# Attention stage of a transformer layer: values in blocks of four heads, and a new order of the blocks on TensorE

### What does this kernel compute?

```python
h = emb_table[x] + pe
qkv = (layernorm(h) @ Wqkv + bqkv)                     # 16 heads of 16
# blocks of 128 queries see the block before, their own and the one after
scores = einsum('bhnqd,bhnkd->bhnqk', qb, kwin) / sqrt(256)
mask = (abs(kpos - qpos) <= 128) & (kpos >= 0) & (kpos < 2048)
attn = softmax(where(mask, scores, -1e30), axis=-1)
out = einsum('bhnqk,bhnkd->bhnqd', attn, vwin)
h = h + out @ Wout + bout
x2 = layernorm(h)
gate = softmax(x2 @ Wg + bg); top 2 of 8, rescaled to sum 1
h = h + sum over the 2 experts e of w_e * (gelu(x2 @ W1[e] + b1[e]) @ W2[e] + b2[e])
```

### What was edited?

The values are multiplied for two pairs of heads in one block: 12 matmuls in f32, in which the output moves round the four groups of 32 partitions, and each finished block is counted once (4 a tile, not 8). A pair's turn on TensorE is now: the scores of one head, the transposed scores, the scores of the other head, and at most a few blocks of other work. The maxima are transposed into bank 7, no longer into bank 0 that the scores use. The chain from the outputs through normalising, transposing and projection to the residual is put into the tile right behind (the projection was two tiles behind). Waits that guard bank 7 are set to match. The drain is the same body with the parts that have no tile left out, over four more turns, where it was written out by hand. GpSimd's small pieces move to other pairs too.

```diff
+QUADS = H // 4
...
+DRAIN = 4
...
-            for t in range(TILES):
-                step(t // RING, t % RING, t)
-
-        def known(t, n):
-
-            return not isinstance(t, int) or 0 <= t + n < TILES
+            for t in range(TILES + DRAIN):
+                step(t)
...
-                wait(sp, s_pv, (t - RING) * PAIRS + PAIRS)
+                wait(sp, s_pv, (t - RING) * QUADS + QUADS)
...
-                wait(sp, s_pv, (t - 1) * PAIRS)
+                wait(sp, s_pv, (t - 1) * QUADS)
...
+            def exponent(t, p):
+                wait(act, s_pt, t * PAIRS + p + 1)
+                wait(act, s_pv, t * QUADS + p // 2 - 1)
+                a_.activation(probs[:, p % 4, :, :, :].rearrange("p j a t -> p (j a t)"),
+                              flat_pt(p), ACT.Exp, scale=SCALE).then_inc(s_exp, 1)
+
+            def body(t):
                 for p in range(PAIRS):
-                    if p == 0 and known(t, -2):
-                        att_copy(t - 2)
+                    if p == 2 and known(t, -1):
+                        out_copy(t - 1)
+                    if p == 4 and known(t, -3):
+                        x_copy(t - 3)
                     if p == 6 and known(t, -1):
+                        att_copy(t - 1)
+                    if known(t):
+                        exponent(t, p)
+                    if p == 3 and known(t, -1):
                         att_hi(t - 1)
-                    wait(act, s_pt, t * PAIRS + p + 1)
-                    wait(act, s_pv, t * PAIRS + p - 3)
-                    a_.activation(probs[:, p % 4, :, :, :].rearrange("p j a t -> p (j a t)"),
-                                  flat_pt(p), ACT.Exp, scale=SCALE).then_inc(s_exp, 1)
-                    if p == 1 and known(t, -1):
-                        out_copy(t - 1)
-                    if p == 2 and known(t, -3):
-                        x_copy(t - 3)
-                    if p == 4 and known(t, -3):
+                    if p == 5 and known(t, -3):
                         gate_exp(t - 3)
-                    if p == 5 and known(t, -2):
-                        x_hi(*ahead(i, u, -2), t - 2)
+                    if p == 7 and known(t, -2):
+                        x_hi(*tile(t, -2))
...
-                v_.tensor_scalar(mT[:], psum[0:H, 0, 0:P], -1.0, -60000.0, ALU.mult, ALU.max).then_inc(s_mT, 1)
+                v_.tensor_scalar(mT[:], psum[0:H, 7, P:2 * P], -1.0, -60000.0, ALU.mult, ALU.max).then_inc(s_mT, 1)
...
-                wait(dve, s_xlo, t)
...
+            def step(t):
+                for p in range(PAIRS):
                     if known(t, 2):
-                        maxima(*ahead(i, u, 2), t + 2, s)
+                        maxima(*tile(t, 2), 2 * p)
+                        maxima(*tile(t, 2), 2 * p + 1)
+                    if known(t, -1):
+                        if p == 2:
+                            normalise(t - 1)
+                        if p == 4:
+                            att_lo(t - 1)
+                        if p == 7:
+                            residual(*tile(t, -1))
                     if known(t, -2):
-                        at = ahead(i, u, -2)
-                        if s == 1:
-                            residual(*at, t - 2)
-                        if s in (2, 3, 4):
-                            statistics(at[1], t - 2, s - 2)
-                    if known(t, -4) and s in (4, 5, 6):
-                        for n in ((0, 1), (2, 3), (4,))[s - 4]:
-                            place(*ahead(i, u, -4), t - 4, n)
-                    if known(t, -2):
-                        if s == 9:
-                            norm2(at[1], t - 2)
+                        if p == 0:
+                            statistics(*tile(t, -2)[1:], 0)
+                        if p == 1:
+                            statistics(*tile(t, -2)[1:], 1)
+                            statistics(*tile(t, -2)[1:], 2)
+                        if p == 6:
+                            norm2(*tile(t, -2)[1:])
+                    if p == 1 and known(t, 1):
+                        wait(dve, s_mrow[t % RING], (t // RING + 1) * 16)
+                        negate_max(t + 1)
+                    if known(t, -4):
+                        if p == 0:
+                            for n in (9, 10, 11):
+                                route(*tile(t, -4), n)
+                        for n in ((), (0, 1), (), (2, 3), (4,), (), (), ())[p]:
+                            place(*tile(t, -4), n)
                     if known(t, -3):
-                        if s == 8:
+                        if p == 4:
                             gate_max(t - 3)
-                        if s >= 10:
-                            for n in ((0,), (1,), (2,), (3, 4), (5, 6), (7, 8))[s - 10]:
-                                route(*ahead(i, u, -3), t - 3, n)
-                    if known(t, -1):
-                        if s == 11:
-                            normalise(t - 1)
-                        if s == 13:
-                            att_lo(t - 1)
+                        for n in ((), (), (), (), (), (0, 1, 2), (3, 4), (5, 6, 7, 8))[p]:
+                            route(*tile(t, -3), n)
...
-                    wait(pe, s_mT, t)
                 wait(pe, s_max, t * H + s - 1)
                 nc.tensor.matmul(psum[:, s % 2, 0:3 * P], qz[0:ONES_ROW, u, p, a, :], ks[0:ONES_ROW, u, p, :],
                                  start=True, stop=True).then_inc(s_sc, 1)
 
             def max_transpose(u, t):
                 wait(pe, s_max, t * H + H)
-                nc.tensor.transpose(psum[0:H, 0, 0:P], mx[:, u % 2, :], ident32[:]).then_inc(s_mtr, 1)
+                wait(pe, s_mT, t)
+                wait(pe, s_h2, t - 2)
+                nc.tensor.transpose(psum[0:H, 7, P:2 * P], mx[:, u % 2, :], ident32[:]).then_inc(s_mtr, 1)
 
             def scores_t(i, u, t, p):
 
@@ -1127,28 +1085,30 @@
                                             qz[0:ONES_ROW + 1, u, p, :, :], start=True, stop=True)
                 last.then_inc(s_pt, 1)
 
-            def values(i, u, t, p):
-                if p == 0:
+            def values(i, u, t, q):
+                if q == 0:
                     wait(pe, s_vl[u % 2], (i * 2 + u // 2 + 1) * 16)
                     wait(pe, s_oT, t)
-                wait(pe, s_sel, (t * PAIRS + p + 1) * 2)
+                wait(pe, s_sel, (t * PAIRS + 2 * q + 2) * 2)
                 for j in range(3):
-                    for a in range(2):
-                        s = 2 * p + a
-                        last = nc.tensor.matmul(psum[32 * (s % 4):32 * (s % 4) + VW, 6, (s // 4) * P:(s // 4 + 1) * P],
+                    for n in range(4):
+                        p, a = 2 * q + n // 2, n % 2
+                        last = nc.tensor.matmul(psum[32 * n:32 * n + VW, 6, q * P:(q + 1) * P],
                                                 vs[:, u % 2, j, a * PAIRS + p, :], probs[:, p % 4, j, a, :],
                                                 start=(j == 0), stop=(j == 2), skip_group_check=True)
                 last.then_inc(s_pv, 1)
 
             def out_transpose(t):
                 wait(pe, s_oT, t + 1)
-                wait(pe, s_ge, t - 1)
+                wait(pe, s_mT, min(t + 3, TILES))
+                ranks_read(t - 3)
                 for b in range(4):
                     last = nc.tensor.transpose(psum[:, 7, b * P:(b + 1) * P], oT[:, b * P:(b + 1) * P], ident32[:])
                 last.then_inc(s_otr, 1)
 
             def att_transpose(t):
                 wait(pe, s_alo, t + 1)
+                wait(pe, s_ge, t - 1)
                 for c in range(2 * DC):
                     last = nc.tensor.transpose(psum16[:, 7, c * P:(c + 1) * P], a16[:, c // DC, (c % DC) * P:(c % DC + 1) * P], ident16[:])
                 last.then_inc(s_atr, 1)
@@ -1167,8 +1127,8 @@
 
             def x_transpose(u, t):
                 wait(pe, s_xlo, t + 1)
-                projection_read(t + 1)
-                wait(pe, s_rt, t * ROUTE_STEPS - (ROUTE_STEPS - 14))
+                wait(pe, s_att, min(t + 3, TILES))
+                ranks_read(t - 1)
                 for c in range(2 * DC):
                     last = nc.tensor.transpose(psum16[:, 7, c * P:(c + 1) * P], x2[:, u, c * P:(c + 1) * P], ident16[:])
                 last.then_inc(s_xtr, 1)
@@ -1177,12 +1137,13 @@
                 wait(pe, s_x2T, t + 1)
                 three_pass(psum[:, 7, 0:E], actT, k.wg16, ones3[:, 0:P], bias3[:, KEPT_G:KEPT_G + E]).then_inc(s_gate, 1)
 
-            def projection_read(t):
-
-                wait(pe, s_h2, min(t + 1, TILES) if isinstance(t, int) else t + 1)
+            def ranks_read(t):
+
+                if t >= 0:
+                    wait(pe, s_rt, t * ROUTE_STEPS + 14)
 
             def rank(t):
-                projection_read(t + 2)
+                wait(pe, s_h2, min(t + 3, TILES))
...
-            def step(i, u, t):
+            def step(t):
                 for p in range(PAIRS):
-                    if p == 0:
```

(174 more changed lines are left out.)

### What does the profiler show before the change?

The page is one execution under the profiler, slowest core; times in us unless marked ns, Lnnn a source line. Parts: engine busy times, 40 slices in busy tenths (PEclk is TensorE's granted clock), DMA queues, the critical chain, the costliest instruction groups (busy, mean ns, idle before and its releaser), DMA issues. The chain is left out here.

```text
span 1217.3 us, 31984 instructions
## 1 busy us (share of the span) xinstructions
PE 1048.1 (86%) x9912; PEld 744.2 (61%) x9913; DVE 776.0 (64%) x2701; ACT 541.8 (45%) x967; POOL 646.0 (53%) x928
## 2 busy tenths in 40 slices
PE   0796974999999999999999971599999999999995
PEld 0242430555555555655555650489999899998995
DVE  6676766667888888888888743345554455544452
ACT  2464550455555555555555551333343334433341
POOL 6424241345555665555555662256666666666653
PEclk9978685899999999999999995799999999999998
DMA  6678784344444444445544310233322232222322
GB/s 222 203 239 287 254 287 103 90 94 110 106 105 107 107 114 110 96 113 109 111 104 103 84 45 22 68 38 53 48 46 49 48 52 44 46 48 51 51 45 27
DMA packets 151373, 122.95 MB, mean 101 GB/s; under 512 B 52490, under 2 KB 144906, under 8 KB 151117
## 3 DMA queue, kind: packets, MB, share of 16 engines
q1 hardware_dynamic: 132060, 95.23, 30.0%
q0 software_dynamic: 19200, 26.33, 11.8%
HBM read 84.05 MB, written 37.59 MB: 100 GB/s over the span
## 5 line engine op out<-in xcount | busy, mean ns | idle before, releaser
L902 DVE CUSTOM_DVE_ANT_0 junk<-psum,masks 128x384 bf16<-128x384 f32 x512 | 276.8, 550 | 67.5 <-PE psum L1112 62.0
L863 ACT ACTIVATE probs<-psum 128x768 f32<-128x768 f32 x256 | 207.4, 811 | 210.0 <-PE psum L1126 207.9
L1390 ACT ACTIVATE gel<-psum,b_col 128x256 f32<-128x256 f32 x312 | 131.0, 471 | 254.7 <-PE psum L1527 254.7
L1366 POOL DMA_INDIRECT out<-y,dst_row x78 | 158.0, 2025 | 158.4 <-DVE y L1477 139.6
L798 POOL TENSOR_SCALAR_AFFINE_SELECT probs<-probs 128x256 f32<-128x256 f32 x256 | 107.8, 421 | 230.5 <-ACT probs L863 229.2
L1138 PE MATMUL psum<-probs,vs 128*17 128x128 f32 x3072 | 214.7, 275 | 1.9 <-POOL probs L800 1.4
L1527 PE MATMUL psum<-xT_e,w 128*128 128x256 f16 x1872 | 212.5, 274 | 2.8 <-ACT xT_e L1381 2.8
L1542 PE MATMUL psum<-w,h 128*128 x1872 | 210.6, 273 | 0.0
L1527 PEld LDWEIGHTS psum<-xT_e,w 128*128 x1872 | 183.9, 98 | 25.3 <-issue 3.2
L1112 PE MATMUL psum<-ks,qz 112*128 112x384 f16 x512 | 149.3, 341 | 54.6 <-DMA ks<-valid_row 18.8
L1542 PEld LDWEIGHTS psum<-w,h 128*128 128x128 f16 x1872 | 181.6, 98 | 20.4
(11 more groups left out here) (152 smaller groups left out, 1210.1 us busy)
## 6 DMA issues: line engine op xcount, KB each, us to landing
w_in<-w SPq DMA_DIRECT2D x32, 512.0 KB, 5.4
vs<-v_rows SPq DMA_DIRECT2D x32, 408.0 KB, 4.7
ks<-k_stack SPq DMA_DIRECT2D x64, 192.0 KB
ks<-k_stack SPq DMA_DIRECT2D x64, 96.0 KB
v_rows<-v_t SPq DMA_DIRECT2D x8, 544.0 KB, 4.1
pe_xs<-pe_tab SPq DMA_DIRECT2D x32, 128.0 KB, 4.4
h_rows<-h_t SPq DMA_DIRECT2D x32, 128.0 KB, 4.0
q_stack<-qk SPq DMA_DIRECT2D x32, 128.0 KB, 2.2
```

The source lines that it names most:

```text
L863: a_.activation(probs[:, p % 4, :, :, :].rearrange("p j a t -> p (j a t)"), flat_pt(p), ACT.Exp, scale=SCALE).then_inc(s_exp, 1)
L902: v_.tensor_tensor_reduce(out=junk[:, s % 2, :], in0=psum[:, s % 2, 0:3 * P], in1=masks[:, r, :], scale=1.0, scalar=-3.0e38, op0=ALU.add, ...
L1366: nc.gpsimd.indirect_dma_start(k.out, bass.IndirectOffsetOnAxis(dst_row[:, u, h:h + 1], 0), y[:, u, h, :], None, compute_op=ALU.add).then_ ...
L1390: nc.scalar.activation(gel[:, u % 2, f, :], psum[:, bank, at:at + SLOT], ACT.Gelu_apprx_tanh, bias=k.b1_col[:, bass.ds(e * FC + f, 1)], sc ...
```

### What were the times without the change?

| | before |
|---|---|
| time, median of 3 (us) | 1218.95 (1217.32 to 1220.0) |
| profiled execution (us) | 1219.09 |
| its span (us) | 1217.3 |
| PE busy in the span | 1048.1 (86%) |
| DVE | 776.0 (64%) |
| ACT | 541.8 (45%) |
| POOL | 646.0 (53%) |
| mean granted TensorE clock | 0.935 of full |

### Faster or slower?

Run time went down by 3.5%.

The changed kernel takes 1175.7 us (median; 1173.5 to 1178.4) against 1219.1 us, a ratio of 0.965 (95% interval 0.962 to 0.967): 43 us less. The profiled execution has a span of 1174.4 us, PE busy 960.7 us (82%), DVE 784.2 (67%), ACT 540.4, POOL 645.9, mean granted clock 0.918.

A forecast was written before the change was run, and what follows sets the result against it. TensorE was taken to bound the attention stage. Savings without fourfold overlap gave 14.2 us a tile, 45 us in all, 1175 us; with it VectorE's floor gave 13.3 or more, about 1147; forecast 1165 us, between 1140 and 1200.

The forecast's parts named there:

- Pace before: Attention stage: TensorE sets the pace, busy 46.9 of 50 us; a tile takes about 15.6 us, VectorE needing about 12.7.
- No wait for the negated maxima: Scores on TensorE: maxima moved to bank 7 end the wait for VectorE's negation, about 0.65 us a tile.
- the open branch: Values on TensorE: if four heads really run at once, 24 records take some 0.75 us instead of 1.54, saving 2.5 us or more a tile.
- smaller term: Values on TensorE: four blocks instead of eight mean fewer changes between whole-array and 17-column work, 0.7 to 0.8 us a tile.
- Transposed scores between the two scores: Order of a pair on TensorE: shortens waits for the bank that VectorE reads, a few tenths of a us.
- Next limit: Attention stage with fourfold overlap: TensorE needs about 11.5 us, VectorE's 12.7 becomes the floor; waits keep a tile at 13.3 or more.
- a branch that was too fast, 1147 us: Whole kernel if four heads overlap in the values: a tile at 13.3 us or more, so about 1147 us.
- one, 1175 us: Whole kernel without the fourfold overlap: a tile falls to about 14.2 us, 45 us in all, so 1175 us.
- Start and drain stay as long: First and last turns: about as long as before, since the last tile's dependent chain is the same.
- The strongest way to the other side: Outputs-to-residual chain: late copies hold the exponents behind them, a microsecond more a tile, 1235 us; slower given 0.10.

### Why was the prediction right in its range and wrong in some of its steps?

The forecast was 1165 us, 1140 to 1200, faster; 1175.7 us were measured. The direction and the range held. The main cause of the gain is that the attention stage was bound by TensorE (46.9 of 50 us busy), and the change takes work and waits off it: with the values in four blocks alone, everything else as before, the kernel took 1196.2 us, which is 24 of the 43 us. The other 19 us belong to the rest of the change together, the other bank for the maxima, the shorter chain and the new drain, which were not taken apart; the new order of a pair is not among them. That the gain ended at 43 us is due to late loads and, close behind them, to VectorE's own work.

- **Pace before: right.** TensorE set it. But 500 us by 32 tiles (15.6 us) mixed short first turns with long ones: a full turn took 16.1 us, and VectorE's share of it about 13.0, not 12.7.
- **No wait for the negated maxima: right.** The 15.3 us of idle in 24 tiles are no longer there. Its price alone was not measured.
- **Values: the open branch was settled.** The forecast left open whether four heads at once take 0.75 us or about 1.5. They take 0.78 us for 24 records, where 12 took 0.77: 3 us of TensorE a turn. But that is time of TensorE and not of the kernel: in the kernel with this part alone a turn fell by 0.7 us only, from 16.1 to 15.4. The forecast's smaller term, 0.7 to 0.8 us a tile from fewer changes between whole-array and 17-column work, was not measured by itself.
- **Transposed scores between the two scores save a few tenths of a us: wrong.** With the scores of both heads together again, the changed kernel took 1170.9 us, 5 us less.
- **Next limit: this step failed.** For four heads at once the forecast named VectorE as the floor, 13.3 us or more a tile, and 1147 us. VectorE was not the floor that was reached: turns took 15.1 us, because the key, query and mask loads came late. The forecast had no term for them. They are issued on SyncE's queue behind the row of maxima and behind a wait for a store to land, some 8 us of issuing, and the time for that had been there only while a turn took 16 us: before the change the queue could still wait 57.3 us in 23 turns for TensorE to free the buffers, after it not at all. With the loads put first in the turn, released earlier, and a third buffer for the residual rows, the same kernel took 1140.0 us, 13.9 us a turn, VectorE busy 308.8 of 320 us. So VectorE's floor is near the forecast once the loads are early, 13.9 us a turn for 13.3 or more, and putting them early is worth 36 us. Late loads are not all of it: with only the order of a pair put back (1170.9 us) the waits for late keys and masks fell from 19.1 and 21.8 us to 2.6 and 4.3, and most turns still took 14.7 us, VectorE busy 70.2 of 75 us. That the stated 1165 lay near the measured time was luck: it stood between a branch that was too fast, 1147 us, and one, 1175 us, that rested on an overlap of only two heads, and 1175.7 us was reached by a wait that was in neither. The 1147 is also 2 us above its own sum (32 tiles at 2.3 us less).
- **Start and drain stay as long: wrong.** They gave 12.1 and 5.9 us of the 42.9. The first five turns, which do only part of the work, have few late loads (2.1 us for keys, 4.4 for masks to 268 us) and took 12.4 to 13.6 us, where the kernel before had 12.0, then 14.3 to 15.1, then 16.0.
- **The strongest way to the other side, late copies in the packed chain, 1235 us: did not come.** TensorE's waits for ScalarE stayed at a few tenths of a us each. The price doesn't come out of its own terms either: a microsecond more in each of 32 tiles is 32 us, which makes 1251 us from the kernel before, not 1235.

Two edits that made the changed kernel slower show more about the limit. Loading the residual rows behind the other loads took 1257.6 us: the stacks came in time and VectorE waited 69 us in 24 turns for the residual instead. Loading them right behind the row of maxima took 1189.3 us: the queue's 122.9 us of waiting for the store turned into 144.9 us of waiting for the maxima, ahead of the same loads. Removing one wait of an in-order queue gained nothing here, as the next item waited for something later in the same turn. TensorE itself had slack: with two heads at a time in a block, 1.0 us a turn more on it, the time was 1176.7 us. And VectorE's work matters at once, by about a third: with the maxima taken over 256 of the 384 keys it had 1.3 us a turn less to do. That gave 0.46 us a turn and 13 us in all with late loads (1162.4 us), and 0.5 us a turn and 16 us with the loads first (1123.8 us).

### What carries over to other kernels?

When a change relieves the engine that sets the pace, work out the period of every in-order queue too, loads among them: what it issues, what it waits for and from which point of the turn, and compare that with the period that is hoped for. Release a buffer by its last reader, and put the loads that the next turn needs ahead of items that wait for results of this one; here the two, with a third buffer, gave 36 us together, and which gave how much was not measured. In this case even turns (16.1 or 13.9 us throughout) went with an engine as the limit, and turns that swung from 13.5 to 19.3 us with late loads. A range that is met does not show that the steps were right: see which wait ends last after the change.

### What did the runs show of the hardware?

Matmuls that write different groups of 32 PSUM partitions overlap (24 records of four groups in 0.78 us, 12 of two groups in 0.77), and one group's can overtake another's. Windows of the values' records in the changed kernel (the count in the first bracket is that of the matmul records in flight, in the second that of the weight loads):

```profile
396.04:396.06 0.02, 0.01 (x2) 0.01 (x2) 1.00 1.12 384
396.06:396.08 0.02, 0.02 (x4) 0.02 (x7) 1.00 0.89 307
...
396.18:396.20 0.02, 0.02 (x8) 0.02 (x4) 1.00 1.38 461
...
396.28:396.30 0.02, 0.02 (x12) 0.02 (x5) 1.00 1.60 538
```

and in the kernel with two heads at a time:

```profile
425.08:425.10 0.02, 0.01 (x2) 0.01 (x2) 1.00 0.22 38
425.20:425.22 0.02, 0.02 (x4) 0.02 (x3) 1.00 0.00 0
...
425.32:425.34 0.02, 0.02 (x8) 0.02 (x4) 1.00 0.73 77
425.40:425.42 0.02, 0.02 (x6) 0.02 (x6) 1.00 1.58 192
425.44:425.46 0.02, 0.02 (x10) 0.02 (x5) 1.00 0.33 115
```

and in the kernel before, whose blocks have two heads only:

```profile
403.90:403.92 0.02, 0.02 (x6) 0.02 (x2) 1.00 1.03 359
```

With four heads in turn, four records start together, about every 0.11 us. With two heads in turn, two start, two again, then four at each of four steps, and two at each of the last two; a block took 1.02 us, not twice 0.77. In the kernel before two heads start two records at each of their six steps and never have more than six in flight, where ten are in flight here. So from the third step on the other two records must be of the other two heads, which stand behind twelve records of the first two in the program, at a time when the first two still have eight of their twelve to start. The Trainium skill, "TensorE: Matmul & The Clock Gate", part "Packing small matmuls — row/col tiling", says that matmuls at different tile positions run concurrently, and here the trace agrees. The same part says that matmuls start in strict program order; the counts above don't fit that, and the measurement decides.

TensorE's clock fell when the loads were late: its mean over 300 to 650 us is 0.95 of full, where the kernel before and the one with loads first have 1.00. Behind a gap of 5.01 us the granted clock was 0.50 (the lower of its two levels, 1.2 of 2.4 GHz), and scores took 0.50 us instead of 0.33. So a late load costs more than the gap. The same page of the Trainium skill, in "Why this matters for your kernels", warns that idle gaps between bursts of matmuls bring the clock down; the trace agrees, at this gap.
